# Sorted in-lists made once in the preparation, and two gathered tiles normalized on GpSimd

**Profile.** The page is one execution under the profiler, slowest core; times in us unless marked ns, Lnnn a source line. Parts: engine busy times, 40 slices in busy tenths (PEclk is TensorE's granted clock), DMA queues, the critical chain, the costliest instruction groups (busy, mean ns, idle before and its releaser), DMA issues. The chain is left out here.

```text
span 3673.5 us, 93376 instructions
## 1 busy us (share of the span) xinstructions
PE 2948.5 (80%) x19557; PEld 1889.6 (51%) x19557; DVE 3293.7 (90%) x13569; ACT 2409.8 (66%) x5752; POOL 2186.8 (60%) x2359
## 2 busy tenths in 40 slices
PE   0355458888888888888886699999999999999998
PEld 0122136666666666666664355555555555555554
DVE  8866569999999999999996799999999999999998
ACT  2000059999999899999996366666666666666665
POOL 0377635554555455455553677777777777777774
PEclk8665579999999999999998799999999999999999
DMA  1000047776666676676664577777776777777775
GB/s 53 1 1 1 7 71 129 131 133 126 134 130 130 124 134 130 124 131 133 133 132 107 135 184 182 182 183 180 182 181 181 181 182 182 183 182 182 181 183 134
DMA packets 626187, 493.55 MB, mean 134 GB/s; under 512 B 330800, under 2 KB 599600, under 8 KB 625680
## 3 DMA queue, kind: packets, MB, share of 16 engines
q1 hardware_dynamic: 568016, 386.66, 42.1%
q0 software_dynamic: 57792, 102.97, 17.3%
HBM read 331.99 MB, written 157.29 MB: 133 GB/s over the span
## 5 line engine op out<-in xcount | busy, mean ns | idle before, releaser
L2569 POOL DMA_INDIRECT s_rows<-h_dram,s_idx x1044 | 992.4, 951 | 292.6 <-issue 242.5
L2161 POOL TENSOR_TENSOR m_q_rows<-m_x1s,m_h1s 128x384 f32<-128x384 f32 x261 | 260.6, 999 | 604.9 <-ACT m_h1s L2219 543.6
L2689 PE MATMUL sp_g<-s_wb,s_hT 128*128 128x512 f16 x2349 | 609.1, 379 | 0.0
L2702 PE MATMUL sp_g<-s_proj,s_onehot 128*128 128x384 f16 x3132 | 594.1, 326 | 0.0
L2153 POOL DMA_INDIRECT m_xg<-in_x_dram,m_idx x522 | 498.1, 954 | 153.3 <-issue 99.7
L2605 ACT ACTIVATE s_proj<-sp_p,s_share 128x384 f16<-128x384 f32 (+1 forms) x522 | 298.0, 571 | 230.6 <-PE sp_p L2677 229.7
L2677 PE MATMUL sp_p<-s_wq,s_dT 128*128 128x384 f16 x1566 | 344.3, 329 | 95.4 <-DVE s_proj L2813 94.3
L2702 PEld LDWEIGHTS sp_g<-s_proj,s_onehot 128*128 128x128 f16 x3132 | 306.3, 98 | 172.0
L2616 ACT ACTIVATE s_ru<-sp_g,s_unscale 128x768 f32<-128x768 f32 x261 | 235.0, 901 | 190.0 <-PE sp_g L2702 190.0
L729 POOL DMA_INDIRECT lists_src<-p_ent,p_pos x240 | 233.6, 974 | 185.2 <-issue 181.2
L2183 ACT ACTIVATE m_h<-m_x,m_nm,m_rs 128x128 f32<-128x128 f32 x783 | 325.7, 479 | 0.2 <-DVE m_nm L2350 0.2
(11 more groups left out here) (282 smaller groups left out, 7807.9 us busy)
## 6 DMA issues: line engine op xcount, KB each, us to landing
m_x<-in_x_dram SPq DMA_DIRECT2D x261, 192.0 KB
h_dram<-m_h1s SPq DMA_DIRECT2D x261, 192.0 KB
q_dram<-m_q_rows SPq DMA_DIRECT2D x261, 192.0 KB
s_h_rows<-h_dram SPq DMA_DIRECT2D x261, 192.0 KB
s_q_rows<-q_dram SPq DMA_DIRECT2D x261, 192.0 KB
out_dram<-s_out_rows SPq DMA_DIRECT2D x261, 192.0 KB
s_erow<-lists_dst SPq DMA_DIRECT2D x261, 128.0 KB
s_erow<-lists_src SPq DMA_DIRECT2D x261, 128.0 KB
```

Of the source, the lines that this page charges most:

```text
L2161: G_.tensor_tensor(q_rows[:, st.slot(4), :], x1s[:, st.slot(4), :], h1s[:, st.slot(4), :], ALU.add).then_inc(S["q"], 1)
L2569: G_.indirect_dma_start(out=rows[:, s4, q, :], out_offset=None, in_=h1_dram[0:G * GROUP, :], in_offset=bass.IndirectOffsetOnAxis(ap=idx[:, ...
L2689: T.matmul(bank[:, t, :], hT[:, st.slot(4), of, t * P:(t + 1) * P], wb[:, w, :], start=(q == 0), stop=False, skip_group_check=True)
L2702: mm = T.matmul(ps_g[s2][:, t, 0:H3], onehot[:, st.slot(4), k, t * P:(t + 1) * P], proj[:, s2, k, w, :], start=False, stop=(k == 1 and w = ...
```

**Starting point.**

| what | value |
|---|---|
| time, median of 3 runs | 3692.56 us |
| span of the profiled execution | 3673.5 us |
| VectorE (DVE) busy over the span | 3293.7 us, 90% |
| TensorE (PE) busy | 2948.5 us, 80% |
| ScalarE (ACT) busy | 2409.8 us, 66% |
| GpSimd (POOL) busy | 2186.8 us, 60% |
| mean DMA traffic | 134 GB/s |

**Reference program.**

```python
edge_index = jnp.stack([src, dst])
h = jnp.maximum(_layernorm(x, axis=-1), 0.0)
x = x + _L0_gnn_ref(h, edge_index, L0_gnn_W1, L0_gnn_b1, L0_gnn_W2, L0_gnn_b2)
h = jnp.maximum(_layernorm(x, axis=-1), 0.0)
x = x + _L1_gnn_ref(h, src, dst, L1_gnn_W_in, L1_gnn_b_in, L1_gnn_W_out, L1_gnn_b_out, L1_gnn_w_ih, L1_gnn_w_hh, L1_gnn_b_ih, L1_gnn_b_hh)

# _L0: row, col = edge_index; the maximum of the messages over the edges of each target
feat = jnp.concatenate([x_col, x[row] - x_col], axis=-1)
h = jax.nn.relu(feat @ W1 + b1)
messages = h @ W2 + b2
out = jax.ops.segment_max(messages, col, num_segments=x.shape[0])

# _L1: means over the edges into and out of each node, then a GRU cell
a_in = _seg_mean(feat_in[src], dst, N)
a_out = _seg_mean(feat_out[dst], src, N)
a = jnp.concatenate((a_in, a_out), axis=1)
h = _gru_cell(a, h, w_ih, w_hh, b_ih, b_hh)
```

**Patch.** The preparation writes no edge records. It stores up to 512 packed edges of each partition as runs, finds for each group where its run starts and whether it goes on in the next partition's, gathers both pieces with the group on its own partition, joins them, and computes on 128 partitions at once, for each slot, the two row numbers, the place of the node in the group, the place if it is the last of its node, and the share of the mean; it also writes the resets of the running maximum. The max layer reads these with two plain loads a group, and its comparisons, sorting products, their copies and the list output are gone. Its two gathered tiles are normalized on GpSimd with one multiply-and-add each; ScalarE keeps the three tiles of x. The lags are four shorter. The last layer reads the in-list's rows, places and shares, and counts for the out-list alone.

```diff
-    edges_dram = nc.dram_tensor("edges_dram", (P * COLS, 4), F32, kind="Internal").ap()
+    in_runs = nc.dram_tensor("in_runs", ((P + 2) * RUN * 2, 1), I32, kind="Internal").ap()
+    in_lists = nc.dram_tensor("in_lists", (G * P, FIELDS), I32, kind="Internal").ap()
+    resets = nc.dram_tensor("resets", (G, P), F32, kind="Internal").ap()
...
-            sp.wait_ge(s_edges, 5)
-            sp.dma_start(edges_dram.rearrange("(p c) f -> p c f", p=P), edge[:, :, :]).then_inc(s_out, 16)
+            sp.wait_ge(s_tmp, 2)
+            sp.dma_start(in_runs[P * RUN * 2:(P + 2) * RUN * 2, :].rearrange("(p c) f -> p (c f)", p=2), no_runs[:, :]).then_inc(s_stored, 16)
             sp.wait_ge(s_trips, 1)
             trips = sp.value_load(kept_i[0:1, 1:2], min_val=1, max_val=MAX_TRIPS)
+            sp.wait_ge(s_runs, 1)
+            sp.dma_start(in_runs[0:P * RUN * 2, :].rearrange("(p c) f -> p (c f)", p=P),
+                         runs[:, :, :].rearrange("p c f -> p (c f)")).then_inc(s_stored, 16)
+            sp.wait_ge(s_lists, 2)
+            for c0, n, p in ((0, WHOLE, P), (WHOLE, 1, LEFT)):
+                if n * p:
+                    g0, g1 = c0 * P, c0 * P + n * p
+                    sp.dma_start(in_lists[g0 * P:g1 * P, :].rearrange("(c p s) f -> p c (s f)", p=p, s=P),
+                                 in_rows[0:p, c0:c0 + n, :, :].rearrange("p c s f -> p c (s f)").bitcast(I32)).then_inc(s_out, 16)
+                    sp.dma_start(resets[g0:g1, :].rearrange("(c p) s -> p c s", p=p), reset_rows[0:p, c0:c0 + n, :]).then_inc(s_out, 16)
...
+            pool.wait_ge(s_run_at, NCH)
+            pool.sem_inc(s_go, 1)
+            pool.wait_ge(s_stored, 32)
+            for c in range(NCH):
+                p = min(P, G - c * P)
+                for k in range(2):
+                    G_.indirect_dma_start(out=pieces[0:p, c, k, :], out_offset=None, in_=in_runs[:, :],
+                                          in_offset=bass.IndirectOffsetOnAxis(ap=run_at[0:p, c, k:k + 1], axis=0)).then_inc(s_pieces, 16)
...
+            T.matmul(sum_ps[:, 2:3], tri_f[:, :], kept[:, 0:1], start=True, stop=True).then_inc(s_start, 1)
+            pe.wait_ge(s_before, 1)
+            for k in range(3):
+                mm = T.matmul(at_ps[k][:, 0:G], ones_f[:, :], before_g[:, k, :], start=True, stop=True)
+            mm.then_inc(s_at, 1)
+            pe.wait_ge(s_first, 1)
+            for c in range(NCH):
+                p = min(P, G - c * P)
+                for k in range(2):
+                    mm = T.matmul(in_ps[0:p, 2 * c + k:2 * c + k + 1], run_f[:, k, c * P:c * P + p], ident_f[:, 0:1], start=True, stop=True)
+            mm.then_inc(s_turned, 1)
...
-            link(V.tensor_copy(quot_i[:, :], quot[:, :]))
-            link(V.tensor_scalar(part_i[:, :], quot_i[:, :], 1, 16, ALU.bitwise_and, ALU.logical_shift_left))
-            link(V.tensor_tensor(over[:, :], iota_e[:, :], df[:, :], ALU.subtract))
-            link(V.tensor_tensor(over[:, :], over[:, :], part_i[:, :], ALU.add))
-            link(V.scalar_tensor_tensor(out=edge[:, :, 0], in0=flag[:, :], scalar=FAR, in1=over[:, :], op0=ALU.mult, op1=ALU.add))
...
-            V.tensor_tensor(past[:, :], viol[:, :], out_f[:, :], ALU.mult).then_inc(s_field, 1)
...
+            v.wait_ge(s_start, 1)
+            link(V.tensor_copy(start[:, 0:1], sum_ps[:, 2:3]))
+            link(V.tensor_tensor(start[:, 1:2], start[:, 0:1], kept[:, 0:1], ALU.add))
+            link(V.tensor_scalar(before_g[:, 0, :], in_first[:, :], start[:, 1:2], None, ALU.is_ge))
+            link(V.tensor_scalar(before_g[:, 1, :], in_first[:, :], start[:, 1:2], kept[:, 0:1], ALU.is_ge, ALU.mult))
+            V.tensor_scalar(before_g[:, 2, :], in_first[:, :], start[:, 0:1], kept[:, 0:1], ALU.is_ge, ALU.mult).then_inc(s_before, 1)
...
+            link(V.tensor_tensor(runs[:, :, 0], sf[:, 0:RUN], kept_run[:, :], ALU.mult))
+            V.scalar_tensor_tensor(out=runs[:, :, 1], in0=cur[:, 1, 0:RUN], scalar=1.0, in1=kept_run[:, :], op0=ALU.add,
+                                   op1=ALU.mult).then_inc(s_runs, 1)
...
+            v.wait_ge(s_pieces, 16 * 2 * NCH)
+            words = in_rows[:, :, :, :].bitcast(I32)
+            link(V.tensor_tensor(joined[:, :, :, :].rearrange("p c s f -> p c (s f)"), pieces[:, :, 0, :], pieces[:, :, 1, :], ALU.bitwise_or))
+            link(V.tensor_copy(to_1[:, :, 1:P + 1], joined[:, :, :, 1]))
+            mine_to = to_1[:, :, 1:P + 1]
+            link(V.tensor_tensor(same_past[:, :, :], mine_to, to_1[:, :, 0:P], ALU.is_equal))
+            link(V.tensor_tensor(same_next[:, :, :], mine_to, to_1[:, :, 2:P + 2], ALU.is_equal))
+            V.tensor_scalar(reset_rows[:, :, :], same_past[:, :, :], RESET, -RESET, ALU.mult, ALU.add).then_inc(s_lists, 1)
+            link(V.tensor_tensor_scan(out=nth[:, :, :].rearrange("p c s -> p (c s)"), data0=same_past[:, :, :].rearrange("p c s -> p (c s)"),
+                                      data1=ones_n[:, :, :].rearrange("p c s -> p (c s)"), initial=0.0, op0=ALU.mult, op1=ALU.add))
+            link(V.tensor_tensor(nth_last[:, :, :], nth[:, :, :], same_next[:, :, :], ALU.mult))
+            link(V.tensor_tensor(nth_last[:, :, :], nth[:, :, :], nth_last[:, :, :], ALU.subtract))
+            link(V.tensor_tensor_scan(out=length[:, :, :].rearrange("p c s -> p (c s)")[:, ::-1],
+                                      data0=same_next[:, :, :].rearrange("p c s -> p (c s)")[:, ::-1],
+                                      data1=nth_last[:, :, :].rearrange("p c s -> p (c s)")[:, ::-1], initial=0.0, op0=ALU.mult, op1=ALU.add))
+            link(V.tensor_scalar(length[:, :, :], length[:, :, :], 1.0, WIDE, ALU.add, ALU.mult))
+            link(V.reciprocal(in_rows[:, :, :, 4], length[:, :, :]))
+            link(V.tensor_copy(words[:, :, :, 0], joined[:, :, :, 0]))
+            link(V.tensor_scalar(words[:, :, :, 1], mine_to, -1.0, 0.0, ALU.add, ALU.max))
+            link(V.scalar_tensor_tensor(out=in_rows[:, :, :, 2], in0=group_f[:, :, 0:1].broadcast_to([P, NCH, P]), scalar=-float(GROUP), in1=mine_to,
+                                        op0=ALU.mult, op1=ALU.add))
+            link(V.tensor_tensor(not_last[:, :, :], mine_to, same_next[:, :, :], ALU.mult))
+            V.tensor_tensor(in_rows[:, :, :, 3], in_rows[:, :, :, 2], not_last[:, :, :], ALU.subtract).then_inc(s_lists, 1)
...
-                def edges_in(st):
-                    e0 = sp.value_load(first_edge[0:1, bass.ds(st.t, 1)], min_val=0, max_val=P * COLS - SPREAD * P)
-                    after(sp, "sorted", st, back=4)
-                    sp.dma_start(win[:, st.slot(UN), :, :].rearrange("p c f -> p (c f)"),
-                                 edges_dram[bass.ds(e0, SPREAD * P), :].rearrange("(p c) f -> p (c f)", c=SPREAD)).then_inc(d_win[st.slot(4)], 16)
+                def list_in(st):
+                    after(sp, "oh", st, back=UN)
+                    sp.sem_inc(S["go"], 1)
+                    after(sp, "bn", st, per=5, back=4)
+                    sp.sem_inc(S["go"], 1)
+                    sp.dma_start(lst[:, st.slot(UN), :], in_lists[bass.ds(st.t * P, P), :]).then_inc(d_lst[st.slot(4)], 16)
+
+                def reset_in(st):
+                    after(sp, "scan", st, back=4)
+                    sp.sem_inc(S["go"], 1)
+                    sp.dma_start(reset[:, st.slot(UN), :], resets[bass.ds(st.t, 1), :].broadcast_to([P, P])).then_inc(d_rst[st.slot(4)], 16)
 
                 def x_in(st):
                     after(sp, "x1", st, back=UN)
                     sp.dma_start(x3[:, st.slot(UN), :, :].rearrange("p t d -> p (t d)"), group_rows(x, st)).then_inc(d_x[st.slot(4)], 16)
-
-                def list_out(st):
-                    after(sp, "idx", st, per=2)
-                    sp.sem_inc(S["go"], 1)
-                    landed(sp, d_lst, st, back=2, per=32)
-                    sp.dma_start(lists[0][bass.ds(st.t * P, P), :], lst[:, st.slot(UN), :]).then_inc(d_lst[st.slot(2)], 16)
-                    sp.dma_start(rows_dram[0][bass.ds(st.t * P, P), :], idx[:, st.slot(4), :]).then_inc(d_lst[st.slot(2)], 16)
...
                 def gather(st):
-                    after(pool, "idx", st, per=2)
-                    after(pool, "h", st, per=5, back=4)
+                    landed(pool, d_lst, st)
+                    after(pool, "hg", st, per=2, back=4)
                     pool.sem_inc(S["go"], 1)
                     for q in range(2):
                         G_.indirect_dma_start(out=xg[:, st.slot(4), q, :], out_offset=None, in_=x[:, :],
-                                              in_offset=bass.IndirectOffsetOnAxis(ap=idx[:, st.slot(4), q:q + 1], axis=0)
+                                              in_offset=bass.IndirectOffsetOnAxis(ap=lst[:, st.slot(UN), q:q + 1], axis=0)
                                               ).then_inc(d_gat[st.slot(4)], 16)
+
+                def gathered_rows(st):
+                    after(pool, "rs", st, per=2)
```

(124 more changed lines are left out.)

151 lines of the change are left out of this document (60 added, 91 removed).

**After the run.** The edit saved 7.3% of the run time.

The changed kernel takes 3423.69 us (median of 4 runs, 3421.11 to 3424.15), the kernel before 3689.11 us in its 4 runs beside it. The ratio is 0.9275, with a 95% interval of 0.9258 to 0.9291. The profiled execution has a span of 3419.3 us, against 3673.5. The latter is 10 us under the quickest of the four runs of the kernel before (3683.45), so the spans differ by 254 us where the medians differ by 265.

The account below looks back on a forecast made before the run. The prediction took VectorE to hold both layers, with other engines close behind. From 3693 us it subtracted 235 (max layer), 52 (last layer) and 10 (fill), with zero for the preparation: 3396 us, 8 times in 10 between 3270 and 3510.

Parts of the forecast that it names:

- 235 in the max layer: Max layer: a gain of 0.9 us a group times 261 groups, 235 us.
- 52 in the last layer: Last layer: one of two counting operations goes with its read-out; 0.2 us a group gained, 52 us.
- 10 in the fill: Start of the max layer: a shorter fill of its pipeline gives 10 us.
- nothing in the preparation: Preparation: some 15 us of edge records lost on VectorE, new work of about the same length gained; zero.
- each is held where the change acts by VectorE with other engines close behind: Both layers: VectorE sets the group; in the max layer it is busy 482 of 500 us, ScalarE 466, TensorE 413.
- The 5.75 us at the start: Max layer before the change: 696 slot comparisons, four a group, in 1000 us, so 5.75 us a group.
- the 4.85 us at the end: Max layer after the change: 4.85 us a group, with four engines near each other waiting for one another.
- VectorE's own need: Max layer: VectorE's need falls from 5.55 to about 4.35 us a group, by 1.2 us of operations removed.
- The straight line through two elementwise shapes: GpSimd, max layer: 999 ns for 384 columns and 734 for 256 give some 0.47 us for 128.
- The 1.5 us each: GpSimd rival, max layer: multiply-and-adds of 1.5 us, 6.4 us a group, about 3810 us; chance of slower 0.04.
- at most 0.35: Last layer: TensorE, busy 565 of 600 us, caps the gain at 0.35 us a group.

Follow-up runs that it names:

- the in-lists alone: The changed kernel with its two gathered tiles normalized on ScalarE again, leaving only the preparation's in-lists: 3604.43 us, ratio 0.9811 to the kernel before.

**Why the prediction was right, and where a step was wrong.**

**The total.** Forecast were 3396 us, between 3270 and 3510; measured were 3424, a gain of 265 us. The forecast gain of 297 us was made of 235 in the max layer, 52 in the last layer, 10 in the fill and nothing in the preparation. The traces have 185, 50, 10 and 8, of 254 together.

**The main cause.** The max layer went from 5.681 to 4.970 us a group, 185 us, because the change shortened two things of the same length at once. One is VectorE's own sequence, busy 5.5 us of a group: four comparisons and two row numbers left it. The other is a ring of waits, in which each step can start only when the one before it is done and the last one leads back to the first: ScalarE's eight normalizations and its deviation of the next x, VectorE's reciprocal and shift (minus mean times reciprocal) of the next x, VectorE's statistics and averages of x1 (x plus the layer's result), and back to ScalarE's deviation of x1 and the normalizations; two of the eight normalizations left it. GpSimd is in it as well: its sum of 384 columns starts behind ScalarE's last normalization, and VectorE's shift ends with it in 131 of 139 groups of the kernel before. With the in-lists alone (VectorE relieved, ScalarE still normalizing all tiles) the layer stayed at 5.668 us a group. With the gathered tiles on GpSimd alone (the ring relieved) it stayed at 5.752, and the whole kernel was 1.0042 of the one before. With the changed kernel and the four comparisons' VectorE time put back it was 5.771. And with the in-lists alone, but the scales and shifts of the next x moved behind the averages of x1 on VectorE, which takes them out of the ring, and the shift out of the time of GpSimd's sum, and adds or removes no operation, it was 4.984, and the kernel took 0.9335 of the time before.

**The step that failed** is "each is held where the change acts by VectorE with other engines close behind": the forecast took VectorE's busy time for the one limit of the max layer, and ScalarE for an engine with a busy sum of its own and not for a part of a ring. VectorE at 96% was one of two limits. By that reading the in-lists alone should have brought most of the layer's gain; they brought 0.013 us a group. The time was met because the change had both halves in it, which the sum counted as relief of four engines in parallel. In that the forecast was lucky: applied to the in-lists alone, VectorE's half, the same reading gave 3485 to 3535 us, and 3604 were measured.

**The size of the max layer's term**, 0.9 us a group, was 0.71. The 5.75 us at the start came from counting operations in a window of 1000 us and were 5.68 by the distances; the 4.85 us at the end were 4.97. VectorE's own need was met, 4.40 us busy of a group (442 of 500 us) where 4.35 were forecast. In a steady group of the changed kernel the reciprocal of the ring comes 4.83 us after the last one (1205.08 and 1209.91 us), and the median distance is 4.91; where the loop turns, every 56 groups, single distances of 9.6 to 9.7 us raise the mean. Two things are of one length again. The ring's round is 4.83 us in that stretch, with VectorE's shift ending when GpSimd's sum ends; and VectorE, 88% busy, waits only 4.4 us for TensorE and 3.6 us for ScalarE in 500, so its sequence leaves little room either. Which of the two sets the 4.9 us stays open: the changed kernel with the ring opened was not tried. With VectorE's wait of 0.18 us ahead of the averages filled by its one-hot operation a group was 0.055 us longer, but VectorE then waited 0.39 us a group for ScalarE's deviation, so that run does not decide it.

**GpSimd's cost.** The straight line through two elementwise shapes gave 0.47 us for a multiply-and-add of 128 columns; it took 0.445. The 1.5 us each that would have made the kernel slower did not come, and GpSimd still waits 0.6 us a group for ScalarE.

**The last layer.** Forecast 0.2 us a group, of at most 0.35, since TensorE was at 94%; measured 0.194, with TensorE at 97%. With the second count put back on VectorE the layer took 6.094 us a group instead of 5.953, so that operation makes 37 of the 50 us; the other 13 stay open.

**The preparation and the fill.** VectorE's first operation of the max layer came 7.7 us earlier, where nothing was forecast; which part of the preparation got shorter was not looked into. The fill is 10.4 us shorter, where 10 were forecast.

**What to carry to other kernels.**

In a pipeline with a fixed order on each engine, a busy share of 96% doesn't prove that this engine alone sets the pace: follow the waits around through the other engines and add up the round, and if it is as long as a group, relieving either one alone can buy nothing (here 0.013 us a group, and a loss of 0.07). Before work is moved to another engine, look for two neighbours in one engine's order of which the first waits for a late result and the second is waited for early: turning them cost nothing here and was worth 0.68 us of 5.67 in the kernel with the in-lists alone. Look at durations as well as waits: an operation that takes four times as long beside another engine's is a wait that no idle time shows. A change of two halves should be run as halves, since its gain can belong to neither alone.

**What the runs showed of the hardware.**

A VectorE operation of five columns with two SBUF inputs (the shift, minus mean times reciprocal) had a median of 518 ns in the kernel before, of 654 with the in-lists alone, of 316 in the changed kernel, and of 165 with the in-lists alone and the order turned, where it runs at another moment. In the sample of the in-lists alone it starts at 1204.01, inside GpSimd's sum of 384 columns (1203.73 to 1204.73), and ends at 1204.75. In 134 of 140 groups of that kernel, between 900 and 1700 us, it starts inside the sum and ends within 0.06 us behind it; with the order turned it never starts inside it, in 159 groups. So it is held until GpSimd's operation ends and adds, in the ring, some half a microsecond to most groups (667 ns in the mean, less 165). By estimate that is 0.5 of the 0.68 us won by turning the order; no run has it alone. The Trainium skill, "SBUF — State Buffer", section "Who interferes with whom", calls the port pair that the two engines share an exclusive lock, which a VectorE operation with two SBUF inputs needs against a GpSimd operation that reads SBUF; the trace agrees, with 0.74 us against 0.165.
